# A fused attention and feed-forward kernel on eight cores: first rows centred ahead of their projection, and a regular order of TensorE's work

## What was changed

In the opening the first rows are centred before they are transposed (the deviation is still applied afterwards), so that their projection needs no correction by the column sum. The correction for the other groups stays. The bias is copied out of PSUM by ScalarE and loaded by ScalarE's queue. The shift of the softmax is found by a matmul against a fixed diagonal of -SCALE in place of a diagonal built by VectorE. Only the first of the first four key tiles is transposed ahead of the queries, the other three after them, and VectorE takes over two copies of ScalarE's. The transposed rows of the first group are loaded late. Projections of groups 2 and 3 become side units; that of group 1 stays behind the third score half. PE_ORDER becomes regular, with one unit behind each weighing until the units run out. The warming matmuls and the places where VectorE runs its remaining normalisation steps change with it.

```diff
-WARM = (6, 5, 8)
-REST_STEPS = (9, 13, 7)
+WARM = (7, 3, 8, 3)
+REST_STEPS = (20, {2: 1, 3: 4}, 4)
...
-UNITS = [("keys", 1), ("keys", 2), ("turn_q", 0), ("turn_h", 0), ("turn_h", 1), ("turn_q", 1), ("keys", 3)]\
+UNITS = [("keys", 1), ("raw", 2), ("raw", 3), ("keys", 2), ("turn_q", 0), ("turn_h", 0), ("turn_h", 1), ("turn_q", 1), ("keys", 3)]\
     + FC1_UNITS[:3] + [("tops",)] + FC1_UNITS[3:] + [("turn_x", 0), ("turn_x", 1)] + FC2_UNITS
...
-RAW_BEHIND = {2: (1, 2), 3: (3,)}
+RAW_BEHIND = {2: 1}
 PE_ORDER = (
-    "SSSSSSPXSSPSSXPSSPSSPXSPSSPXSSSXPXSPSSSXPPSSSXPSSXPXSSSXPXPSSXSSXP"
-    "SSPPSSXSPSSPSXPSSSXPSSPSSXPSSXPSSXPSSXPXSSPSSXPXSSSXPSSXPXSSP"
-    "SSPPSXSSPSSXPSSXPPSSXSSPSSXPSSXPSSSXPSSXPXSSPSSPXSSPSSXPSSXP"
-    "SSPSSPXSSPSSPPSSXSSPSSXPSSPSSXPSSPSSXPSSXPSSPSSPSSPPP"
+    "SSSSSSPXSSPXSSPXSSPXSSPXSSPXSSPXSSPXSSPXSSPXSSPXSSPXSSPXSSPXSSPXSSP"
+    "SSPSSPXSSPXSSPXSSPXSSPXSSPXSSPXSSPXSSPXSSPXSSPXSSPXSSPXSSPXSSP"
+    "SSPSSPXSSPXSSPXSSPXSSPXSSPXSSPXSSPXSSPXSSPXSSPXSSPXSSPXSSPXSSP"
+    "SSPSSPXSSPXSSPXSSPXSSPSSPSSPSSPSSPSSPSSPSSPPP"
 )
...
# ScalarE
+            act.dma_start(bq_sb[:, :], bq_row).then_inc(bq_loaded, 16)
...
-            act.dma_start(xT[:, :, :, :].rearrange("p g h n -> p g (h n)"), x_cols).then_inc(x_cols_loaded, 16)
+            act.dma_start(xT[:, 1:GROUPS, :, :].rearrange("p g h n -> p g (h n)"), x_cols[:, 1:GROUPS, :]).then_inc(x_cols_loaded, 16)
+            act.wait_ge(bq_in_psum, 1)
+            act.activation(bq_by_place.rearrange("p (c h d) -> p c h d", h=EH, d=HD),
+                           bq_ps.rearrange("p (h d c) -> p c h d", h=EH, d=HD), ACT.Copy).then_inc(bq_saved, 1)
             act.wait_ge(w_sum_in_psum, 1)
-            act.activation(minus_w_sum_by_place.rearrange("p (c h d) -> p c h d", h=EH, d=HD),
-                           w_sum_ps.rearrange("p (h d c) -> p c h d", h=EH, d=HD), ACT.Copy).then_inc(w_sum_by_place, 1)
...
-            act.wait_ge(key_bank_turned, 1)
-            act.activation(keys[:, 0, FIRST_KEYS, :].rearrange("p c n -> p (c n)"), key_bank[0], ACT.Copy).then_inc(keys0_ready, 1)
-            for i in range(2):
-                act.wait_ge(query_bank_turned, i + 1)
-                act.activation(queries[:, 0, i * 4:(i + 1) * 4, :].rearrange("p c n -> p (c n)"), query_bank[i], ACT.Copy)\
-                    .then_inc(queries0_ready, 1)
+            act.wait_ge(query_bank_turned, 1)
+            act.activation(queries[:, 0, 0:4, :].rearrange("p c n -> p (c n)"), query_bank[0], ACT.Copy).then_inc(queries0_ready[0], 1)
...
# VectorE
             def scaled(out):
-                return dve.scalar_tensor_tensor(out=out.rearrange(rows_by_place, h=EH),
-                                                in0=q_rows[:, 0, :].rearrange(flat_by_place, h=EH, d=HD),
-                                                scalar=ln_rstd[:, 0:1], in1=bq_ps.rearrange(by_place, h=EH, d=HD),
+                return dve.scalar_tensor_tensor(out=out, in0=raw_ps[0].rearrange(by_place, h=EH, d=HD), scalar=ln_rstd[:, 0:1],
+                                                in1=bq_by_place.rearrange(flat_by_place, h=EH, d=HD),
                                                 op0=ALU.mult, op1=ALU.add)
...
                 dve.wait_ge(step, 2)
+                dve.tensor_scalar(x0_centred, x_in[:, 0, :], ln_mv[:, 0, 0:1], None, ALU.subtract).then_inc(first_centred, 1)
...
                 yield from inverse_deviation(step, 2 * LATER + 2, 1, 2 * GROUPS)
                 dve.wait_ge(step, 2 * LATER + 2 + 2 + 3 * NEWTON)
+                for g in range(2, GROUPS):
+                    dve.wait_ge(side_in_psum, side_count(0, ("raw", g)))
+                    centre(g, raw_ps[g])
+                    dve.wait_ge(centred, g)
+                    dve.sem_inc(side_free, 1)
+                    yield
...
-                for g in range(first, last):
-                    dve.tensor_scalar(own_diag[:, max(g - 1, 0), :], ident[:, :], own_top[:, g:g + 1], None, ALU.mult)\
-                        .then_inc(own_diag_ready, 1)
...
-                dve.tensor_reduce(head_top[:, first:last], source.rearrange("p (g n) -> p g n", n=P), AX.X, ALU.max)\
-                    .then_inc(head_top_ready, 1)
-                dve.wait_ge(head_top_ready, min(first, 1) + 1)
-                dve.tensor_scalar(shift[:, first:last], head_top[:, first:last], -SCALE, None, ALU.mult)\
+                dve.tensor_reduce(shift[:, first:last], source.rearrange("p (g n) -> p g n", n=P), AX.X, ALU.min)\
...
+            dve.wait_ge(key_bank_turned, 1)
+            dve.tensor_copy(keys[:, 0, 0, :], first_key_ps).then_inc(keys0_ready, 1)
             dve.wait_ge(tops_in_psum, 1)
             head_shifts(0, 1, top0_ps)
+            dve.wait_ge(query_bank_turned, 2)
+            dve.tensor_copy(queries[:, 0, 4:8, :].rearrange("p c n -> p (c n)"), query_bank[1]).then_inc(queries0_ready[1], 1)
+            dve.wait_ge(key_bank_turned, 2)
+            dve.tensor_copy(keys[:, 0, 1:4, :].rearrange("p c n -> p (c n)"), key_bank[0][:, P:4 * P]).then_inc(keys0_ready, 1)
             for _ in range(REST_STEPS[0]):
                 next(rest)
...
# TensorE
             keep_warm(bank[4], WARM[0])
             pe.wait_ge(ident_ready, 2)
-            pe.wait_ge(x_loaded[0], 16)
+            pe.wait_ge(first_centred, 1)
             for h in range(EH):
-                mm = pe.transpose(x0_ps[:, h * P:(h + 1) * P], x_in[:, 0, h * P:(h + 1) * P], ident[:, :])
+                mm = pe.transpose(x0_ps[:, h * P:(h + 1) * P], x0_centred[:, h * P:(h + 1) * P], ident[:, :])
             mm.then_inc(x0_turned, 1)
+            pe.wait_ge(bq_loaded, 16)
+            pe.matmul(bq_ps, ones[0:1, :], bq_sb[:, :], start=True, stop=True).then_inc(bq_in_psum, 1)
             keep_warm(bank[4], WARM[1])
+            pe.wait_ge(x0_T_ready, 1)
+            pe.wait_ge(wq_loaded, 16)
+            raw(0).then_inc(raw_in_psum, 1)
             pe.wait_ge(minus_ones_ready, 1)
-            pe.wait_ge(wq_loaded, 16)
             for k in range(EH):
                 mm = pe.matmul(w_sum_ps, minus_ones, wq_sb[:, k, :], start=(k == 0), stop=(k == EH - 1))
             mm.then_inc(w_sum_in_psum, 1)
-            pe.wait_ge(x0_T_ready, 1)
-            raw(0)
-            pe.wait_ge(bq_loaded, 16)
-            pe.matmul(bq_ps, ones[0:1, :], bq_sb[:, :], start=True, stop=True).then_inc(bq_in_psum, 1)
+            keep_warm(bank[4], WARM[3])
             pe.wait_ge(key_hi_spread[0], 1)
             pe.wait_ge(key_lo_spread[0], 1)
-            turn_keys0(0).then_inc(key_bank_turned, 1)
+            turn_keys0(0, 1).then_inc(key_bank_turned, 1)
...
             pe.wait_ge(query_hi_spread, 2)
             pe.wait_ge(query_lo_spread, 2)
             turn_queries0(1)
+            turn_keys0(1, 4).then_inc(key_bank_turned, 1)
```

More of the change, by code:

```diff
@@ L51 @@
 PROJECT_FROM = 4
-RAW_BEHIND = {2: (1, 2), 3: (3,)}
+RAW_BEHIND = {2: 1}
 PE_ORDER = (
-    "SSSSSSPXSSPSSXPSSPSSPXSPSSPXSSSXPXSPSSSXPPSSSXPSSXPXSSSXPXPSSXSSXP"
-    "SSPPSSXSPSSPSXPSSSXPSSPSSXPSSXPSSXPSSXPXSSPSSXPXSSSXPSSXPXSSP"
-    "SSPPSXSSPSSXPSSXPPSSXSSPSSXPSSXPSSSXPSSXPXSSPSSPXSSPSSXPSSXP"
-    "SSPSSPXSSPSSPPSSXSSPSSXPSSPSSXPSSXPSSXPSSPSSPSSPPP"
+    "SSSSSSPXSSPXSSPXSSPXSSPXSSPXSSPXSSPXSSPXSSPXSSPXSSPXSSPXSSPXSSPXSSP"
+    "SSPSSPXSSPXSSPXSSPXSSPXSSPXSSPXSSPXSSPXSSPXSSPXSSPXSSPXSSPXSSP"
+    "SSPSSPXSSPXSSPXSSPXSSPXSSPXSSPXSSPXSSPXSSPXSSPXSSPXSSPXSSPXSSP"
+    "SSPSSPXSSPXSSPXSSPXSSPSSPSSPSSPSSPSSPSSPSSPSSPPP"
 )
@@ L179, in build_program @@
         q_rows = sb("q_rows", [P, GROUPS, EMB])
-        own_diag = sb("own_diag", [P, LATER, P])
         q_sq = sb("q_sq", [P, GROUPS, EMB])
@@ L188, in build_program @@
         ident = sb("ident", [P, P])
+        minus_scale = sb("minus_scale", [P, P])
         ones = sb("ones", [P, P])
@@ L198, in build_program @@
         own_top = sb("own_top", [P, GROUPS])
-        head_top = sb("head_top", [P, GROUPS])
         shift = sb("shift", [P, GROUPS])
@@ L214, in build_program @@
         x0_T = res[:, 0, :, :]
+        x0_centred = q_rows[:, 0, :]
         minus_w_sum = acc_T[:, 0:EMB]
-        minus_w_sum_by_place = attn_T[:, :, :].rearrange("p h n -> p (h n)")
+        bq_by_place = attn_T[:, :, :].rearrange("p h n -> p (h n)")
         bq_bc = acc_T[:, EMB:2 * EMB]
@@ L254, in build_program @@
         ident_ready = sem("ident_ready")
+        minus_scale_ready = sem("minus_scale_ready")
         ones_ready = sem("ones_ready")
@@ L263, in build_program @@
         bq_in_psum = sem("bq_in_psum")
-        w_sum_by_place = sem("w_sum_by_place")
+        bq_saved = sem("bq_saved")
         w_sum_saved = sem("w_sum_saved")
@@ L280, in build_program @@
         key_bank_turned = sem("key_bank_turned")
-        queries0_ready = sem("queries0_ready")
+        queries0_ready = [sem("queries0_first_ready"), sem("queries0_rest_ready")]
         keys0_ready = sem("keys0_ready")
@@ L289, in build_program @@
         own_top_ready = sem("own_top_ready")
-        own_diag_ready = sem("own_diag_ready")
```

(95 more changed lines are left out.)

## The computation

```python
xn = _layernorm(x, axis=-1)
s = _L0_attn_ref(xn, wq, bq, wu, bu)
g = _silu(_L0_ffn_ref(xn, ln_gamma, ln_beta, fc1_q, fc1_scales, fc1_bias, fc2_q, fc2_scales, fc2_bias))
x = x + s * g

def _L0_attn_ref(x, wq, bq, wu, bu):
    q = jnp.einsum('bse,oe->bso', x, wq) + bq
    qh = q.reshape(HEADS, b, s, hd)          # keys and values are the queries
    kh = qh
    vh = qh
    scores = jnp.einsum('hbqd,hbkd->hbqk', qh, kh) * scale
    attn = jax.nn.softmax(scores, axis=-1)
    out = jnp.einsum('hbqk,hbkd->hbqd', attn, vh).reshape(b, s, emb)
    return jnp.einsum('bse,oe->bso', out, wu) + bu

def _L0_ffn_ref(x, ...):
    h = layernorm(x) * ln_gamma + ln_beta
    y = _silu(h @ dequant(fc1_q, fc1_scales) + fc1_bias)
    return x + 0.5 * (y @ dequant(fc2_q, fc2_scales) + fc2_bias)
```

## Baseline

| | before |
|---|---|
| time, median of 3 runs | 170.64 us (170.63 to 170.71) |
| profiled execution | 170.55 us, span 169.0 us |
| spans of the eight cores | 166.6 to 169.0 us |
| TensorE busy | 156.6 us (93%) |
| ScalarE busy | 142.2 us (84%), of which the exponentials 131.9 us in 128 instructions |
| ScalarE idle before an exponential, waiting for scores | 7.2 us in 11 places |
| VectorE busy | 73.7 us (44%) |
| GpSimd busy | 35.8 us (21%) |
| granted TensorE clock, 7 to 13 us, 13 to 20 us, 20 to 28 us | 0.88, 0.62, 1.00 |
| the own-length diagonal pass of VectorE in the opening (line 702) | 0.29 us |

### Its profile

How to read it: one execution, slowest core, us unless ns; L and a number is a source line. 1 busy time by engine, 2 the same in 40 slices (tenths; PEclk the granted TensorE clock), 3 DMA queues, 4 the chain that set the end, 5 groups by cost and what they waited for, 6 DMA issues and landing times.

```text
span 169.0 us, 3209 instructions; the slowest of 8 cores (166.6 to 169.0 us)
## 1 busy us (share of the span) xinstructions
PE 156.6 (93%) x977; PEld 63.2 (37%) x977; DVE 73.7 (44%) x168; ACT 142.2 (84%) x150; POOL 35.8 (21%) x48
## 2 busy tenths in 40 slices
PE   6959999999999999999999999999999999999770
PEld 6745542243432333433324333433332343332260
DVE  1463347948355694134365843133335303132060
ACT  3268399989897999999899997999899999999700
POOL 5051402657001420304444004000000000001800
PEclk9985899999999999999999999999999999999999
DMA  5779200099999999970000000000000000000211
GB/s 102 182 215 301 108 4 0 2 125 114 116 114 112 125 114 112 121 77 4 0 0 0 6 0 0 0 4 0 0 2 4 0 0 0 4 0 0 64 41 37
DMA packets 9319, 9.33 MB, mean 55 GB/s; under 512 B 1105, under 2 KB 8530, under 8 KB 9042
## 3 DMA queue, kind: packets, MB, share of 16 engines
q1 hardware_dynamic: 9154, 8.55, 36.7%
q10 hardware_dynamic: 144, 0.52, 1.2%
HBM read 3.83 MB, written 0.52 MB: 26 GB/s over the span
## 4 chain that ended last, share of the span: by engine, by line
PE 80%; DVE 9%; issue 4%; ACT 3%; DVEq 1%; ACTq 0%; POOL 0%; POOLq 0%
PE accs L1177 30%; PE scores L1137 22%; PE accs L1119 6%; PE accs L1129 6%; PE scores L1012 4%; ACT ring L560 3%; PE accs L1033 3%; PE accs L1193 2%; DVE hn L686 1%; PE accs L1106 1%; DVE y_pre L787 1%; DVE keys L741 1%; DVE q_rows L678 1%; PE scores L1016 1%; PE scores L1200 1%
## 5 line engine op out<-in xcount | busy, mean ns | idle before, releaser
L560 ACT ACTIVATE ring<-scores,shift 128x1024 f32<-128x1024 f32 x128 | 131.9, 1124 | 8.2 <-PE scores L1137 7.2
L1177 PE MATMUL accs<-ring,values 128*32 128x512 f32 x512 | 67.0, 603 | 0.8 <-ACT ring L560 0.7
L1137 PE MATMUL scores<-queries,keys 64*128 64x512 f32 x256 | 49.7, 457 | 1.1 <-ACT ring L560 0.8
L1137 PEld LDWEIGHTS scores<-queries,keys 64*128 64x128 f32 x256 | 21.9, 187 | 46.0 <-issue 45.0
L811 DVE SCALAR_TENSOR_TENSOR u_half<-accs,s_eighth,u_half 128x512 f32<-128x512 f32 x14 | 10.5, 751 | 26.2 <-PE accs L1129 26.2
L1177 PEld LDWEIGHTS accs<-ring,values 128*32 128x32 f32 x512 | 10.9, 108 | 23.9 <-issue 23.8
L485 POOL TENSOR_SCALAR y_hi<-y_sb 128x512 fp32r<-128x512 f32 x8 | 5.0, 621 | 46.3 <-DVE y_sb L800 46.3
L497 POOL TENSOR_TENSOR xn<-hT,hn 128x256 f32<-128x256 f32 x3 | 2.2, 730 | 51.4 <-DVE hn L817 51.4
L791 DVE SCALAR_TENSOR_TENSOR y_pre<-accs,cols,y_pre 128x512 f32<-128x512 f32 x8 | 6.0, 751 | 11.5 <-PE accs L1119 11.5
L487 POOL TENSOR_TENSOR y_lo<-y_sb,y_hi 128x512 fp32r<-128x512 f32 x8 | 10.3, 1282 | 1.2
L787 DVE TENSOR_SCALAR y_pre<-accs,cols 128x512 f32<-128x512 f32 x8 | 6.5, 808 | 8.6 <-PE accs L1119 8.6
(11 more groups left out here) (114 smaller groups left out, 116.9 us busy)
## 6 DMA issues: line engine op xcount, KB each, us to landing
w_int<-fc_q SPq DMA_DIRECT2D x2, 1024.0 KB, 9.9
keys<-q_hi SPq DMA_DIRECT2D x12, 128.0 KB, 7.6
keys<-q_lo SPq DMA_DIRECT2D x12, 128.0 KB, 8.7
queries<-q_hi SPq DMA_DIRECT2D x12, 64.0 KB, 7.2
queries<-q_lo SPq DMA_DIRECT2D x12, 64.0 KB, 8.8
xT<-x_cols ACTq DMA_DIRECT2D x1, 512.0 KB, 5.0
out_cols<-xn SPq DMA_DIRECT2D x4, 128.0 KB, 2.7
x_in<-x_rows SPq DMA_DIRECT2D x1, 384.0 KB, 4.6
```

Source lines behind the costliest of these rows:

```text
L560: act.activation(ring[:, n % RING, :], score_ps[n % SCORE_SLOTS], ACT.Exp, bias=0.0 if again else shift[:, g:g + 1], scale=SCALE).then_inc ...
L1137: mm = pe.matmul(target[:, b * QT:(b + 1) * QT], keys[half, g, c, :], queries[half, g, 4 * h:4 * h + 4, :].rearrange("p c n -> p (c n)"), ...
L1177: mm = pe.matmul(acc_ps[g % 2][q * VW:(q + 1) * VW, :], values[:, g, c, :], ring[:, (2 * t + q // 2) % RING, q % 2 * QT:(q % 2 + 1) * QT], ...
```

## On the chip

The kernel now needs 2.1% more time.

The changed kernel takes 174.25 us (median of 4 runs, 173.95 to 174.43) against 170.63 us of before. The ratio is 1.0209, with a 95% interval of 1.0195 to 1.0223: slower by 2.1%, and outside the predicted range. The profiled execution's slowest core has a span of 172.7 us, against 169.0 us. A few executions in the experiments took 186 to 188 us with one die at a lower clock; the ratios, unlike the medians, leave them out.

A forecast was written before the change was run, and what follows sets the result against it. ScalarE's exponentials and TensorE were taken to share the bound, after an opening that is a chain of dependences. The terms -1.3 - 0.4 - 0.5 + 0.7 gave -1.5 us, or 169.1 us, between 167.6 and 170.8 us.

The forecast's parts named there:

- the price of the order: Chunks ahead of 48: 43 units and one projection against 39 and three cost about 0.7 us where TensorE is the bound.
- The cost of a chunk: Chunk with a unit: TensorE needs about 2.31 us against some 2.06 us for two exponentials; without one, ScalarE bounds.
- the last 12 chunks without units: End of the kernel: bound by ScalarE, so these chunks can't repay the 0.7 us lost earlier.
- The rival that was named: Regular order starves ScalarE 0.25 us per chunk up to 52, waits for VectorE's 20 early steps: near 171.4 us; slower 0.16.
- the forecast path: Opening: earlier query split, then dropped diagonal pass and moved copies, bring the first exponential to near 12.2 us.
- the split of the queries: Opening: with rows centred first, projection finishes before the deviation; split starts near 7.2 us instead of 8.53, 1.3 us earlier.
- The dropped diagonal pass and the moved copies: Opening: dropping the diagonal pass and moving copies off ScalarE should give another 0.3 to 0.5 us.
- 1.3 + 0.4 + 0.5 = 2.2 us: Opening gains: earlier split 1.3 us, diagonal pass and copies 0.4 us, projections behind the third score half 0.5 us.
- The gap of 2.26 us behind the third half: Three projections there idle ScalarE 2.26 us; one alone should hide behind exponentials; 0.5 us counted as kept.

## Looking back

### Why the prediction was wrong

The forecast was 169.1 us and faster; measured were 174.25 us, 2.1% slower than before.

**The main cause is the regular order of TensorE's work.** With the old order put back in the changed kernel, and the whole new opening kept, it takes 170.28 us, 4.0 us less and level with the 170.63 us of before. From the ninth exponential to the last the changed kernel needs 138.2 us, the one with the old order 133.8 us, the kernel before 133.5 us.

**The step that failed: the price of the order.** It was put at +0.7 us, from the number of units ahead of chunk 48; it measured +4.4 us between the ninth and the last exponential (138.2 us against 133.8 us with the old order in the same kernel), of 4.7 us that this stretch grew in all. Two things were mis-sized or missing:

- *Waits in ScalarE's program, 2.8 us, not seen at all.* The tanh of a hidden tile stands in ScalarE's program behind a fixed exponential. With every unit directly behind a weighing its sum arrives later than that place: the trace shows ScalarE idle ahead of each of the eight tanh, 0.37 to 0.72 us, 4.0 us in all (1.2 us before). With each tanh one exponential later the waits vanish and 1.0 us comes back as waits for scores, so the other 2.9 us had been idle time with scores ready to be worked on; the stretch from the ninth to the last exponential takes 2.8 us less, and the kernel 172.29 us. The Trainium skill, in "PSUM — Partial Sum Buffer", section "Engine vs sequencer instructions", states that ScalarE's queue is strictly first in, first out; by that rule a late tanh holds up the exponentials behind it, and the trace agrees (the 4.0 us above).
- *Units packed where TensorE is the bound.* A unit, two score halves and a weighing are 2.33 us, two exponentials about 2.06 us, so each chunk with a unit starves ScalarE, and a run of chunks with one each has no slack to catch up. The cost of a chunk was right (2.31 us forecast), but the sum asked only how many more units stand ahead of chunk 48, and not how closely they lie. On top of the later tanh, three units moved from chunks 40 to 46 to every second chunk at the end saved 1.8 us there and cost 0.6 us at the end: 171.05 us, level with before. Six moved to neighbouring chunks at the end saved 2.7 us and cost 2.0 us. It was right that the last 12 chunks without units repay nothing: the last 24 exponentials take 25.3 us with no unit behind chunk 54 or later, and took 25.3 us with four units there. But that a unit costs nothing there holds for the old order only: in the regular one each cost 0.2 us with a free chunk between and 0.3 us in neighbouring chunks (two runs that differ in the number of units and in the place of the tanh too). Three of the four in the old order lie in neighbouring chunks too, so distance alone doesn't decide it; what else does was not isolated.

Of the 4.7 us these account for 2.8 and 1.1 us. With both edits in place 0.4 us is left to the old order in the same kernel, and another 0.4 us to the kernel before. Part of what remains is TensorE standing 1.7 us (0.5 us before) ahead of the transposes of the normalised rows until VectorE has split the queries; no run isolated it.

**The rival that was named** (ScalarE starved in every chunk up to 52, and VectorE's early steps in the way, 171.4 us) had the right sign and the right engine. It was 2.9 us short, and slower had a chance of 0.16. It lacked the tanh, for the same reason: only TensorE's string was read, not ScalarE's program that hangs on it.

**The opening: the first exponential came at the forecast time on five cores, but not by the forecast path, and part of that was luck.** It was forecast near 12.2 us, and five cores start it at 12.2 to 12.7 us, the other three at 14.6 to 15.0 us, against 13.5 to 14.4 us before. Three things behind the figure were wrong:

- *The projection does not finish before the deviation.* For that reason the split of the queries was to start near 7.2 us, 1.3 us earlier. On all eight cores the split still waits for the projection: on core 0 the deviation is ready at 7.10 us and the split starts at 7.74 us, on the slowest core at 9.87 us.
- *The dropped diagonal pass and the moved copies, put at 0.4 us, did not show.* From the split to the first exponential the cores at full rate take 4.5 us before and after. On core 0 of the kernel before, whose rows the forecast used, it was 5.3 us, because its granted clock was at 0.5 from 11.6 us on; the 0.8 us by which it fell to 4.5 us on that core made up for the late split.
- *The first projection runs at the lower of TensorE's two rates on three cores,* 1.73 or 1.91 us for its four matmuls instead of 1.03 us, and the time of the kernel is that of the slowest core. In the two traces with the old opening (the kernel before, and the same with the new order) all 16 cores take 1.03 us; in the six traces with the new opening 20 of 48 cores take 1.73 to 1.91 us. So the new opening brings this with it. It puts TensorE's first transposes behind the centring and runs 6 instead of 10 warming matmuls behind them; which of its changes does it, no run isolated.

The kernel before has three cores with a low clock too, but later: their granted clock falls to 0.5 for 6.8 us from about 12 us on, and its two projections of 3.51 us lie there. Which cores are hit differs from trace to trace. The Trainium skill, in "TensorE: Matmul & The Clock Gate", section "What's actually happening", states that the number of matmuls at the low clock varies between runs of one kernel with the phase at its start; the spread among the cores of one execution agrees (first exponential at 12.2 to 15.0 us).

**What was gained early was mostly given back by the ninth exponential.** Forecast were 1.3 + 0.4 + 0.5 = 2.2 us. The ninth exponential starts at 22.1 to 24.3 us, against 22.8 to 25.2 us: 0.7 to 0.9 us. The gap of 2.26 us behind the third half is gone as forecast (the first eight exponentials take 8.15 us on end), but it had stood on the three cores with the low clock alone and was 0.35 us on the others. And ScalarE then idles 0.6 to 1.9 us ahead of the ninth. There TensorE reaches the projection of group 2, now a unit, and on six of the eight cores it can't start until VectorE has worked through 20 steps of the normalisation and then copied the keys. By trace only: on the slowest core the projection starts 0.86 us after TensorE was ready for it, right behind that copy.

### What to carry to other kernels

When one engine's program is reordered, read the programs of the others that hang on it: an instruction placed at a fixed point of an in-order engine turns a result that comes 0.7 us late into up to 0.7 us of idle time, though other work is ready or becomes so meanwhile (here 2.9 of 3.9 us were lost by it). Where two engines run close to balance with few buffers between them, count the load by neighbouring chunks and not by quarters. A light chunk between heavy ones helped here (0.2 instead of 0.3 us for each unit, between two runs that differ in more), but did not make them free. And a gain in the opening of a program on several cores counts only as far as the slowest core has it: read the first milestone on every core.

### What was not expected of the hardware

In each of the changed kernel and its variants with the new opening, three or four of the eight cores run their first projection at the lower rate and the others do not, at the same place of the same program: the first exponential starts at 12.2 us or, on the unluckiest cores, at 15 to 16 us. With the old opening none of 16 cores does. On the slowest core of the kernel after the rate is told by the length of the matmuls (1.91 us against 1.03 us for four); the granted clock of that stretch is printed as 1.00, since that core's first clock record comes at about 10 us. So at the very start of a program the lengths are the safer sign. From exponential 8 on the same cores agree within 0.2 us.
